# Row transposes of a mixture-of-experts block: DMA from SBUF to SBUF in place of TensorE

**Profiler page.** The page is one execution under the profiler, slowest core; times in us unless marked ns, Lnnn a source line. Parts: engine busy times, 40 slices in busy tenths (PEclk is TensorE's granted clock), DMA queues, the critical chain, the costliest instruction groups (busy, mean ns, idle before and its releaser), DMA issues.

```text
span 1959.0 us, 26629 instructions; the slowest of 8 cores (1935.2 to 1959.0 us)
## 1 busy us (share of the span) xinstructions
PE 1829.6 (93%) x9644; PEld 870.8 (44%) x9644; DVE 710.4 (36%) x1663; ACT 507.9 (26%) x749; POOL 527.7 (27%) x548
## 2 busy tenths in 40 slices
PE   4899999999999999999959999898989898999996
PEld 2354444444444444444424444444444444444443
DVE  3665444444444444555552222121212121222221
ACT  4454222222222223444421221111111121122111
POOL 1000000000000000000015555454545454555551
PEclk9899999999999999999969999999999999999998
DMA  9897999999998569756547798979897989784442
GB/s 235 210 139 98 129 134 123 123 137 116 124 134 100 108 122 232 205 180 208 162 97 118 141 233 149 227 144 237 140 245 138 249 153 235 133 230 82 70 83 43
DMA packets 82312, 302.04 MB, mean 154 GB/s; under 512 B 52752, under 2 KB 53008, under 8 KB 60560
## 3 DMA queue, kind: packets, MB, share of 16 engines
q0 software_dynamic: 72256, 239.84, 71.1%
q1 hardware_dynamic: 9936, 60.51, 8.8%
HBM read 1509.70 MB, written 111.67 MB: 828 GB/s over the span
## 4 chain that ended last, share of the span: by engine, by line
PE 80%; DMA 10%; issue 3%; DVE 3%; ACT 1%; POOL 1%; SPq 0%; POOLq 0%; ACTq 0%; DVEq 0%
PE ps L504 11%; PE ps L522 11%; PE ps L531 11%; PE ps L589 8%; PE ps L654 7%; DMA cw<-w3c,ixc 6%; PE ps L723 6%; PE ps L663 6%; PE ps L702 6%; PE ps L672 6%; PE ps L689 6%; DMA xs<-x 3%; PE ps L632 2%; DMA xn<-xn 1%; PE ps L548 1%
## 5 line engine op out<-in xcount | busy, mean ns | idle before, releaser
L427 POOL DMA_INDIRECT ww<-w,ixr x228 | 227.5, 998 | 193.5 <-PE ps L654 67.8
L504 PE MATMUL ps<-xT,ws 128*128 128x512 bf16 x1024 | 235.7, 384 | 4.7 <-ACT xT L1061 3.9
L522 PE MATMUL ps<-xT,ws 128*128 128x512 bf16 x1024 | 233.5, 381 | 0.0
L531 PE MATMUL ps<-xT,ws 128*128 128x512 bf16 x1024 | 231.5, 379 | 0.0
L589 PE MATMUL ps<-wo,U 128*128 128x512 bf16 x1024 | 228.3, 379 | 0.0
L654 PE MATMUL ps<-ww,xTb 128*128 x624 | 150.2, 397 | 27.2 <-issue 26.0
L1162 ACT ACTIVATE sg<-ps 128x512 f32<-128x512 f32 x78 | 46.6, 597 | 435.0 <-PE ps L672 220.6
L504 PEld LDWEIGHTS ps<-xT,ws 128*128 128x128 bf16 x1024 | 101.0, 99 | 129.2 <-issue 5.6
L531 PEld LDWEIGHTS ps<-xT,ws 128*128 128x128 bf16 x1024 | 100.2, 98 | 120.9
L522 PEld LDWEIGHTS ps<-xT,ws 128*128 128x128 bf16 x1024 | 100.2, 99 | 118.8 <-issue 2.7
L702 PE MATMUL ps<-cw,hT 128*128 128x512 bf16 x624 | 147.4, 379 | 5.1 <-issue 5.1
(11 more groups left out here) (176 smaller groups left out, 1814.1 us busy)
## 6 DMA issues: line engine op xcount, KB each, us to landing
w3c<-w POOLq DMA_DIRECT2D x14, 2048.0 KB, 57.3
ws<-wp POOLq DMA_DIRECT2D x15, 1536.0 KB, 28.1
xs<-x SPq DMA_DIRECT2D x16, 1024.0 KB, 18.9
xb<-x SPq DMA_DIRECT2D x16, 1024.0 KB, 7.3
y<-xb SPq DMA_DIRECT2D x16, 1024.0 KB, 4.5
w2c<-w POOLq DMA_DIRECT2D x7, 2048.0 KB, 63.9
wo<-wo POOLq DMA_DIRECT2D x4, 2048.0 KB, 16.2
ww<-w POOLq DMA_DIRECT2D x4, 2048.0 KB, 19.8
```

Source lines behind the costliest of these rows:

```text
L427: e.indirect_dma_start(out=dst, out_offset=None, in_=src, in_offset=bass.IndirectOffsetOnAxis(ap=ix[:, b:b + 1], axis=0), bounds_check=las ...
L504: ins = e.matmul(out=bi[:], lhsT=w[:, k * 128:(k + 1) * 128], rhs=xT[c][:, k * 512:(k + 1) * 512], start=(k == 0), stop=(k == 15))
L522: ins = e.matmul(out=bf[:], lhsT=w[:, 2048 + k * 128:2048 + (k + 1) * 128], rhs=xT[c][:, k * 512:(k + 1) * 512], start=(k == 0), stop=(k = ...
L531: ins = e.matmul(out=bg[:], lhsT=w[:, 4096 + k * 128:4096 + (k + 1) * 128], rhs=xT[c][:, k * 512:(k + 1) * 512], start=(k == 0), stop=(k = ...
```

**Starting point.**

- median of 3 runs: 1960.86 us (1957.93 to 1961.95)
- profiled execution, its own time: 1961.03 us
- span of its slowest core (core 3): 1959.0 us
- spans of the eight cores: 1935.2 to 1959.0 us
- TensorE busy: 1829.6 us, 93%
- VectorE, ScalarE, GpSimd busy: 36%, 26%, 27%
- DMA queue of GpSimd (software_dynamic): 239.84 MB, 71.1% of 16 engines
- DMA queue of SyncE (hardware_dynamic): 60.51 MB, 8.8%
- the chain that ended last: PE 80%, DMA 10%, issue 3%, DVE 3%

**Task.**

```python
def reference(x, Wi, Wf, Wg, g_norm_weight, Wo, router_w, w1, w2, w3):
    # x: [8, 2048, 2048] float32
    h = layernorm(x)
    i, f, g = h @ Wi.T, h @ Wf.T, h @ Wg.T
    gate = sigmoid(f)
    _, o = associative_scan(combine, (gate, silu(i) * (1 - gate)), axis=1)
    rms = rsqrt(mean(g * g) + EPS)
    x = x + (g * rms * g_norm_weight * (o * sigmoid(o))) @ Wo.T
    xf = layernorm(x)                       # rows of 2048
    logits = xf @ router_w.T                # 8 experts
    vals, idx = top_k(logits, 2)
    wts = softmax(vals)
    # expert e: 2048 -> 1024 (w1 and w2) -> 2048 (w3)
    out_e = (silu(xf @ w1[e]) * (xf @ w2[e])) @ w3[e]
    return x + sum_k wts[k] * out_{idx[k]}
```

**Patch.** SyncE, once its earlier stores are issued, issues one DMA transpose for each block, from `xg` to `xTb`, on its hardware queue. It waits for the gather of the block and, from block 2 on, for the last products with w1 and w2 of block b-2, which read the same buffer. TensorE's `xtr` and ScalarE's `xbev` go, and with them their semaphores; TensorE waits for the transfer ahead of the first products of a block. The gather of block 2 is issued ahead of the loop, and that of block b+3 in block b behind the load of the first half of w3; a gather waits until the transpose that read its buffer has landed.

```diff
--- before.py
+++ after.py
@@ -280,9 +280,10 @@
         q_w0 = SN("q_w0", 2)
         q_w1 = SN("q_w1", 2)
         q_s = SN("q_s", 2)
-        p_ga, p_up, p_ht, p_xb = S("p_ga"), S("p_up"), S("p_ht"), S("p_xb")
+        p_ga, p_up, p_ht = S("p_ga"), S("p_up"), S("p_ht")
         p_h0, p_d = S("p_h0"), S("p_d")
-        a_sg, a_xb, a_y = S("a_sg"), S("a_xb"), S("a_y")
+        a_sg, a_y = S("a_sg"), S("a_y")
+        t_x = [S("t_x%d" % i) for i in range(2)]
         v_t, v_h, v_ht, v_y = S("v_t"), S("v_h"), S("v_ht"), S("v_y")
         block = ctx.enter_context(nc.Block())
 
@@ -319,6 +320,13 @@
                 if 1 <= t <= NT - 4:
                     e.wait_ge(y_st[q], 16 * ((t - 1) // 3 + 1))
                     e.dma_start(out=xb[q][:], in_=x_d[(t + 3) * 128:(t + 4) * 128, :]).then_inc(xb_ld[q], 16)
+            e.wait_ge(v_tab, 1)
+            for b in range(NBLK):
+                e.wait_ge(q_g[b % 2], 16 * (b // 2 + 1))
+                if b >= 2:
+                    e.wait_ge(p_up, 2 * b - 2)
+                e.dma_start_transpose(out=xTb[b % 2][:].rearrange("p (k n) -> p k n", k=16),
+                                      in_=xg[b % 2][:]).then_inc(t_x[b % 2], 16)
 
         @block.gpsimd
         def _(e):
@@ -419,6 +427,8 @@
             lasty = e.to_reg(L + PADROWS - 1)
 
             def gather(b):
+                if b >= 2:
+                    e.wait_ge(t_x[b % 2], 16 * (b // 2))
                 e.indirect_dma_start(out=xg[b % 2][:], out_offset=None, in_=xn_d,
                                      in_offset=bass.IndirectOffsetOnAxis(ap=gix[:, b:b + 1], axis=0),
                                      bounds_check=lastrow, oob_is_err=False).then_inc(q_g[b % 2], 16)
@@ -445,6 +455,7 @@
             e.wait_ge(y_st[0], 16)
             for i in range(1, 4):
                 e.wait_ge(y_st[i], 80)
+            gather(2)
             for b in range(NBLK):
                 if b >= 1:
                     e.wait_ge(p_d, 4 * b)
@@ -458,11 +469,10 @@
                             e.wait_ge(p_up, 2 * b + 1 + u // 2)
                         for par in range(2):
                             wget(unit[par][u], w12u_d if u < 3 else w2c_d, ixr[u][par], b, q_u[u][b % 2])
-                    if b + 2 < NBLK:
-                        e.wait_ge(p_xb, 2 * b + 4)
-                        gather(b + 2)
                     e.wait_ge(p_h0, b + 1)
                     wget(cw[0][:], w3c_d, ixc[0], b + 1, q_w0[(b + 1) % 2])
+                    if b + 3 < NBLK:
+                        gather(b + 3)
             scatter(NBLK - 1)
             e.wait_ge(q_s[0], 16 * 20)
             e.wait_ge(q_s[1], 16 * 19)
@@ -621,30 +631,16 @@
                                lhsT=TTs[:, i * 128:(i + 1) * 128], rhs=selb[:], start=True, stop=True)
             ins.then_inc(p_O, 1)
 
-            def xtr(b, half):
-                n = 2 * b + half
-                if half == 0:
-                    e.wait_ge(q_g[b % 2], 16 * (b // 2 + 1))
-                if n >= 1:
-                    e.wait_ge(a_xb, n)
-                for k in range(8):
-                    kk = half * 8 + k
-                    ins = e.transpose(out=psb[5][:, k * 128:(k + 1) * 128],
-                                      in_=xg[b % 2][:, kk * 128:(kk + 1) * 128], identity=ident)
-                ins.then_inc(p_xb, 1)
-
             def offset(b):
                 return e.value_load(poff[0:1, b:b + 1], min_val=0, max_val=40960)
 
-            xtr(0, 0)
-            xtr(0, 1)
             e.wait_ge(v_tab, 1)
             off = offset(0)
             GA, UP, HT = ps[0], ps[1], ps[7]
             DN = [ps[2], ps[3], ps[4], ps[6]]
             for b in range(NBLK):
                 xt = xTb[b % 2]
-                e.wait_ge(a_xb, 2 * (b + 1))
+                e.wait_ge(t_x[b % 2], 16 * (b // 2 + 1))
                 if b == 0:
                     e.wait_ge(e0_ld[0], 16)
                 if b >= 1:
@@ -679,8 +675,6 @@
                     ins = e.transpose(out=psb[7][:, k * 128:(k + 1) * 128],
                                       in_=hb[:, k * 128:(k + 1) * 128], identity=ident)
                 ins.then_inc(p_ht, 1)
-                if b < NBLK - 1:
-                    xtr(b + 1, 0)
                 if b == 0:
                     e.wait_ge(e0_ld[3], 16)
                 if b >= 1:
@@ -711,7 +705,6 @@
                                               in_=hb[:, (4 + k) * 128:(5 + k) * 128], identity=ident)
                         ins.then_inc(p_ht, 1)
                 if b < NBLK - 1:
-                    xtr(b + 1, 1)
                     off = offset(b + 1)
                 e.wait_ge(v_ht, 2 * b + 2)
                 if b == 0:
@@ -1143,14 +1136,7 @@
             e.wait_ge(p_TT, NT)
             e.activation(out=TTs[:], in_=ps[5][:], func=AF.Copy).then_inc(a_TT, 1)
 
-            def xbev(b, half):
-                e.wait_ge(p_xb, 2 * b + half + 1)
-                e.activation(out=xTb[b % 2][:, half * 1024:(half + 1) * 1024], in_=psb[5],
-                             func=AF.Copy).then_inc(a_xb, 1)
-
             e.wait_ge(v_tab, 1)
-            xbev(0, 0)
-            xbev(0, 1)
             GA = ps[0]
             DN = [ps[2], ps[3], ps[4], ps[6]]
             for b in range(NBLK):
@@ -1160,9 +1146,6 @@
                     if n:
                         e.wait_ge(v_t, n)
                     e.activation(out=sg[:], in_=GA[:], func=AF.Sigmoid).then_inc(a_sg, 1)
-                if b < NBLK - 1:
-                    xbev(b + 1, 0)
-                    xbev(b + 1, 1)
                 if b >= 2:
                     e.wait_ge(q_s[b % 2], 16 * (b // 2))
                 for dc in (0, 2):
```

**Forecast.** The prediction took TensorE as busy most of the time, with the DMA engines setting part of the pace; +20 us of DMA time up to 1650 us less 11 us given back behind made +9 us, 1970 us, range 1930 to 2025.

**After the run.** The edit cost 6.8% of the run time.

| | before | changed |
|---|---|---|
| median of the timed runs | 1961.4 us | 2089.07 us |
| ratio (95% interval) | | 1.068 (1.0644 to 1.0717) |
| profiled execution | 1961.03 us | 2090.51 us |
| spans of the eight cores | 1935.2 to 1959.0 us | 1972.0 to 2088.7 us |
| mean of these eight spans | 1948 us | 2018 us |

The changed kernel is 6.8% slower. Some executions have one die at a lower clock: the ratios leave them out, the medians told here move by less than 2 us without them, and a time given from one or two executions is from those without it. The metric is the slowest core, and it lost more than the others: in the profiled execution its span grew by 130 us, and the mean of the eight by 70 us.

A forecast was written before the change was run, and what follows sets the result against it.

The forecast's parts named there:

- The bound named: Expert stage, 1250 to 1650 us: DMA engines busy 88 to 90 percent, 2.7 us idle in a block of 25 us.
- TensorE's part: Expert stage: transposes of gathered rows removed from TensorE, 0.78 us a block, 30 us at most over 38 blocks.
- The price of a transpose on the engines: Added 512 KB transfer per block in the expert stage: 3.5 us estimated, lower bound 2.3 us from half a plain store.
- the prediction's rule: Up to 1650 us, engine time of a transpose over the idle 2.7 us, times 25 blocks: +20 us at 3.5 us.
- The latency, said to stay hidden: The transfer in each expert-stage block has about 29 us between the buffer's release and its use, so its latency costs nothing.
- The waits for gathered rows: Expert stage: 10 us of waits for gathered rows would go, as gathers run a block earlier.
- the other side: Expert stage: transposes fit the engines' idle time, 31 blocks gain 0.78 us, gather waits go: 1932 us; faster 0.36.
- a dear transpose: Expert stage: a transpose that costs the DMA engines 6 us or more would give 2020 us; slower 0.52.

**Why the prediction was wrong.**

**The main cause.** The change lost 128 us (1961 to 2089 us) because a transposing DMA is dear where its packets meet the weight loads. Each of the 39 transfers of 512 KB is 2080 packets of 252 bytes on average. With the same bytes, waits and orders but a plain copy in its place, the kernel took 1965 us, so 124 us go with the transposing form. With no weights moved in the stage, the DMA transposes made the kernel 31 us faster (1896 to 1865 us), so the transposes alone aren't slow: it is the meeting with the loads. A plain copy has 144 packets of 3.6 KB; whether the transposing or the many small packets are dear was not told apart.

**How it comes about.** Two parts were seen. The first is contention. With transposes of a constant tile issued beside the kernel before, and nothing waiting for them, it took 2020 and 2030 us, so contention by itself costs 58 to 68 us there. The traffic of GpSimd's queue needed 4.80 to 5.41 us of all engines per MB on its eight cores, 4.89 to 5.38 in the changed kernel, and 4.68 to 4.78 before. The second is order. In the changed kernel each gather stands in GpSimd's queue ahead of weight loads and waits until an earlier transpose has landed, 74.5 us in nine waits of up to 10.9 us, with the loads behind it. (Before, the gathers waited 74.3 us for TensorE's transposes, in 37 waits of up to 4.2 us, so the sum alone is no loss.) With the gather issued where that transpose must have landed, the kernel took 2025 us, 64 us less. But that is the slowest core: the mean of the eight went from 1948 us before to 2018 us with the change (2024 and 2031 us in two more executions) and only back to 2008 us with the gathers moved. So contention slows every core, and the order adds above all to the slowest one. The times of these two experiments are each from one or two executions and from different kernels, and in the run with the gathers moved the packets took less time too (4.4 us a transposed block in place of 7.3 on the slowest cores), so the two parts need not add up. Whether it is the gather's wait or its place that gave the 64 us was not told apart, though the place alone moved nothing in the kernel before (1966.5 against 1962 us).

The granted clock of TensorE is lower where it waits. That of the slowest core fell from 0.979 to 0.951, and behind a wait sixteen products took 5.31 us in place of 3.45; the six groups of products are busy 30 us more in sum, at the 1.2 GHz level for a larger part.

**The bound named.** The prediction said that the DMA engines set part of the pace, with 2.7 us idle in a block of 25 us. That held: with a plain copy, whose 1.3 us of engine time fit into this idle time, the removal of 30 us of TensorE's transposes still brought nothing (1965 us). The Trainium skill states in "DMA: Bandwidth & Descriptors", section "Issuing engines are not separate DMA queues", that transfers started by the scalar, sync or gpsimd engine run on the same 16 DMA engines and interleave. The traces agree: transposes from SyncE's queue raised the time per MB of GpSimd's queue by 14% on the slowest core and by 3% to 9% on the seven others.

**The size of TensorE's part.** It was put at 0.39 us for eight transposes and 30 us over 38 blocks. It is right: 31 us with no weights moved. The step that went wrong is that this part would be given back wherever DMA isn't full, and 11 us of it was counted behind 1650 us; in the changed kernel the delayed loads moved into that stretch, whose DMA share rose from 0.67 to 0.98.

**The price of a transpose on the engines.** This is the step that failed first. The price was taken as 3.5 us, from half a plain store of 1024 KB, and only what it exceeds the 2.7 us of idle time by was charged. On the slowest cores a plain copy of 512 KB took 1.3 us of the engines, a transposing one 2.8 us with no weights moved, 4.1 us beside the loads with nothing waiting for it, and 7.3 us in the changed kernel (4.6 to 7.6 over its eight cores). So the term was mis-sized, 7.3 in place of 3.5 us. And a term was missing: the sum took the weight loads to be no slower, and they were, by 14% per MB on the slowest core. Per block, the 4.3 MB of GpSimd's queue and the transpose took 4.3 x 5.38 + 7.3 = 30 us of the engines' time, in blocks that took 28.6 us (800 us / 28); before it was 4.3 x 4.73 = 20 us in blocks of 24.2 us. The missing term shows where the price was small: with 4.1 us a transpose the prediction's rule gives (4.1 - 2.7) x 25 = 35 us for the transposes that nothing waits for, and 58 to 68 us were measured. The Trainium skill says in "Advanced Engine Details and Errata", section "X-Bar Transpose (TRN2)", that transposing DMAs are as fast as regular ones on TRN2. The runs here disagree: in the same stage 4.1 us of engine time beside the loads, against 1.3 for a plain copy of the same size, and the measurement decides.

**The latency, said to stay hidden.** The prediction gave the transfer 29 us between the buffer's release and its use. It fails: in the changed kernel four transposes of 40 to 43 us from issue to landing stand in the chain of waits, TensorE waited 32.5 us for them in the stage, of which 16 us at its start, and GpSimd 74.5 us. The prediction looked at the reader of the buffer alone and missed the second waiter, the next gather in the queue of the weight loads.

**The waits for gathered rows.** The prediction counted 10 us of them as gone with gathers one block ahead. The rows that it names show none, but the trace has 9.7 us after 1150 us. Over the whole stage they were 20.0 us, 10.2 of them at its start. With only the gathers moved ahead 7.0 us at the start were left, and no time was won (1966.5 us): in its trace the waits for the second half of w3 were 20.1 us, where they were 8.0. That trace is of a quicker execution, 1947.1 us, so the waits of the two are compared only roughly.

**The direction and the other side.** Slower was the forecast, and slower came, but 128 us in place of 9, outside the range that ended at 2025 us. The prediction did name a dear transpose as a danger, 2020 us from 6 us on; its own rule gives 1961 + (6 - 2.7) x 25 - 11 = 2032 us there, and 2065 us with the 7.3 us that came, still short of 2089. The way to the other side, transposes that fit into the idle time, did not come even with a plain copy; it came, 31 us faster, only with no weights moved.

**What to carry to other kernels.**

Before work is moved from an engine to the DMA queues, read the DMA share of the stage where it will run, and price the transfer beside that traffic: a transpose that took 2.8 us of engine time on lightly loaded engines took 4.6 to 7.6 us where the engines had been busy 0.9 of the time, and the other traffic took 3% to 14% more time per MB. Look for every waiter on the new transfer, above all one that stands in order ahead of other loads, and compare all cores, as the slowest one can lose twice what the mean loses (130 against 70 us here). And time saved on an engine that already waits for weights in every few blocks is not gained: the removal of TensorE's transposes was worth 31 us with no weights moved, and nothing with them, even with a plain copy in their place.

**What the runs showed of the hardware.**

- The issuing instruction of a DMA transpose on SyncE lasts longer beside other traffic: 2.0 us (median) and at most 2.9 us with no weights moved, 9.3 us and up to 33.8 us beside weight loads, while that of a plain copy of the same size took 0.465 us beside them. Five transposes of 96 KB in place of one of 512 KB, at most two of them in flight, took 1.3 us each to issue and at most 2.9 us, beside the same loads:

```profile
L328 SPq DMA_DIRECT2D xTb<-xg x39: 464/465/581, 1008.2 to 1891.8; - x39
```

```profile
L333 SPq DMA_TRANSPOSE spare<-cbs x195: 1178/1254/2881, 1007.3 to 1971.0; - x195
```

- The cores of the changed kernel differ by 117 us (1972.0 to 2088.7 us) where they differed by 24 us before, and the slowest is not always the same: core 2 in this execution, core 3 in two others. With the gathers issued where no transpose is left to wait for they differ by 37 us (1986.3 to 2023.7 us), with a plain copy by 22 us (1935.6 to 1957.2 us). Why one core suffers more from the same transposes than another was not tried.
- Why a transpose on one queue lengthens the time of the packets on another is not shown by these runs; they show that it does (4.73 to 5.38 us per MB on the slowest cores), and that a plain copy doesn't do it (4.63). With no weights moved it hardly does (5.19 us per MB with TensorE's transposes, 5.34 with the DMA's, of gathers and scatters alone).
